# Both layer norms' row scaling moved from VectorE to ScalarE for five of eight batches

## The chip, the cores and the metric

The kernel runs on one core of a Trainium2 chip. The metric is the device time of one launch in microseconds (us), the median of several runs. Every time below is in us unless it is marked ns.

## The reference

One transformer layer with a skip connection around each half, on x of 4 batches x 512 tokens x 256 features:

```
x = x + tanh(g_xattn[0]) * attention(layernorm(x), ctx, ctx)   # 16 heads of 16, window of 64 keys each side
x = x + tanh(g_ffn[0])   * experts(layernorm(x))               # 8 experts, 2 chosen per token

layernorm(x) = (x - mean) / sqrt(var + 1e-5)
```

There is a projection with a bias after attention, and each expert is silu(x W1) * (x W2) times W3. What matters here is layernorm: it is made twice per batch, so eight times in all, each time for 4 tiles of 128 tokens x 256 features.

## The kernel before

The kernel is written engine by engine. A function `schedule()` writes out one list of steps by hand, and each of the five engines walks through this list and does its own part of each step; semaphores hold the engines together. So an engine's instructions stand in a fixed order, and a wait in one step holds all that the same engine has in later steps.

The list goes batch by batch. A batch has 16 steps `v` of attention (4 groups of 4 heads, 4 key tiles each). In one step TensorE makes the scores of two pairs of heads into the banks PK0 and PK1 (`score`, L1254 and L1259), ScalarE takes the exponential of each (L761), and TensorE multiplies by the values (`pv`, L1275) one step later. TensorE's scores of the next step wait until ScalarE has emptied the same bank. Spread between these steps stand:

- the next batch's score maxima (`smax`): TensorE makes a unit into one of two PS banks (L1212, L1219), VectorE reduces it (L932), and only then is the bank free again;
- preparing the batch after the next: `ln1` (statistics on VectorE, L893 to L898, then the power -0.5 on GpSimd, L652), `xn` (the normed rows XN, L902 to L908), `qturn` (TensorE transposes them, L1186, each tile waiting for its rows) and the splitting into three parts (L919 to L926);
- finishing the batch before: `yturn`/`ynorm` (L1285, L959, L960), projection and residual (L1315, L972), `ln2` (L979 to L984, power on GpSimd L681), `xn2` (the normed rows XN2, L991), `gturn` (transposes, L1303), a half-precision copy for the experts (ScalarE L775, VectorE L1048, GpSimd L687), the gate (L1315, L1052), the choice of two experts and their ranks (L1060 to L1117), and the sending of rows;
- scanning the expert weights for their maxima beside the first three batches (`wscan`, L996), and beside the fourth splitting them into a high half on ScalarE (`whigh`, L790) and a low half on VectorE (`wlow`, L1033), each needing the other's last.

Where the text speaks of stage 0, 1, 2 or 3, it means the stretch in which attention runs for batch 0, 1, 2 or 3. The row maxima of a batch end in `mrow`, `mturn` and a DMA into QS (L752), which the first scores of the next stage wait for. After stage 3 comes the experts' part, in which nothing is changed.

The normed rows are one VectorE instruction per tile, with mean and 1/deviation as operands that are read per partition. XN and XN2 are one buffer each, and TensorE reads them through the semaphores `xn_ready` and `xn2_ready`.

Of the kernel before, what the change touches and what calls it, by code (L numbers as in the profile page):

```python
# [28 lines left out]
ALU = mybir.AluOpType  # L29
ACT = mybir.ActivationFunctionType  # L30
AX = mybir.AxisListType

P = 128
B, T, D = 4, 512, 256
H, HD, WINDOW = 16, 16, 64
E, FI, TOPK = 8, 512, 2
NTOK = B * T
TPB = T // P
NT = NTOK // P
DB, FB = D // P, FI // P  # L40
# [226 lines left out]
def build(nc, x, ctx_in, ctx_t, g_xattn, g_ffn, wp, bp, wg, w1, w2, w3, cst, cstb, pad, ones, out, xs):  # L267
# [12 lines left out]
    with ExitStack() as stack:  # L280
        def sb(name, shape, dt=F32):
            return stack.enter_context(nc.sbuf_tensor(name, shape, dt))
# [4 lines left out]
        def sem(name):  # L287
            return stack.enter_context(nc.semaphore(name))

        CF, CB = sb("CF", [P, NCF]), sb("CB", [P, NCB], BF16)  # L290
        X = sb("X", [P, NT, D])
        C = sb("C", [P, 2, TPB, D])
        VA = sb("VA", [P, 2, TPB, H, 2 * HD])
        XN = sb("XN", [P, TPB, DB, HD, H // DB])
# [17 lines left out]
        ST1, MV = sb("ST1", [P, TPB, 6]), sb("MV", [P, B, TPB, 2])  # L312
        ST2, MV2 = sb("ST2", [P, TPB, 6]), sb("MV2", [P, TPB, 2])
        VE, RS, HALF = sb("VE", [P, 2, TPB]), sb("RS", [P, B, TPB]), sb("HALF", [P, TPB])
        VE2, RS2 = sb("VE2", [P, TPB]), sb("RS2", [P, TPB])
        GT = sb("GT", [P, 2])
        TG = sb("TG", [P, 2])
# [99 lines left out]
        parts_ready = [sem("k_parts_ready"), sem("q_parts_ready")]  # L417

        stack_in = [[sem("k_even_in"), sem("k_odd_in")], [sem("q_even_in"), sem("q_odd_in")]]
        first_in, ts_ready = sem("k_first_in"), sem("ts_ready")  # L420
        s_ready, max_taken = sem("s_ready"), sem("max_taken")
        mrow_ready = sem("mrow_ready")
# [297 lines left out]
        def _(act):  # L720
            for step in steps:
                kind = step[0]
                if kind in ("pturn", "gturn") and step[1] < B - 2:
                    act.wait_ge(pm_full, pm_use[step])
                    if step[2] == 1:
                        act.wait_ge(v_ready, step[1] + 3)
                    nc.scalar.activation(ts_of(step)[:, :, :, :], bank_of(step)[:, :].rearrange(
                        "p (t b q) -> p t b q", t=2, b=DB), ACT.Copy).then_inc(ts_ready, 1)
                if kind == "part1":
                    b, side = step[1:]  # L730
                    for half in range(2 if b else 0):
                        stacks_landed(act, b - 1, side, half)
# [110 lines left out]
        def _(dve):  # L843
# [3 lines left out]
            def chain(ins):  # L847

                done[0] += 1
                ins.then_inc(dve_step, 1)  # L850
                dve.wait_ge(dve_step, done[0])
# [35 lines left out]
            for step in steps:  # L887
# [11 lines left out]
                elif kind == "xn":  # L899
                    b = step[1]  # L900
                    dve.wait_ge(rstd_ready, b + 1)
                    chain(nc.vector.tensor_scalar(RS[:, b, :], RS[:, b, :], Q_SCALE, None, ALU.mult))  # L902
                    if b:
                        dve.wait_ge(q_turned, 4 * b)
                    for t in range(TPB):
# [79 lines left out]
                elif kind == "xn2":  # L985
                    b = step[1]
                    dve.wait_ge(rstd2_ready, b + 1)
                    if b >= 1:
                        dve.wait_ge(sent, 16 * TOPK * TPB * b)
                    for t in range(TPB):  # L990
                        nc.vector.tensor_scalar(XN2[:, t, :], X[:, 4 * b + t, :], MV2[:, t, 0:1],  # L991
                                                RS2[:, t:t + 1], ALU.subtract, ALU.mult).then_inc(xn2_ready, 1)
# [452 lines left out]
```

## Time and profile before

| what | value |
|---|---|
| median of 3 runs | 452.14 us (451.44 to 453.75) |
| profiled execution, its own time | 452.34 us |
| its span, from first to last instruction | 450.2 us |
| TensorE (PE) busy | 370.9 us, 82% of the span |
| VectorE (DVE) busy | 295.6 us, 66% |
| ScalarE (ACT) busy | 189.5 us, 42% |
| GpSimd (POOL) busy | 134.5 us, 30% |
| mean granted TensorE clock | 0.914 of full speed |

The profile's page gives each engine's busy time over the whole span, so it is an average over stages with different limits. The trace also gives each instruction's start, its duration, the idle time ahead of it with what ended that, and the chain of work that ended last.

### The profile page before, as it was taken

To read this page: it belongs to the slowest core of one execution; us is meant where nothing else is said; L and a number is where in the kernel's file an instruction comes from. 1 tells how busy PE (TensorE), PEld (TensorE's weight loads), DVE (VectorE), ACT (ScalarE), POOL (GpSimd) and SP (SyncE) were. 2 spreads that over 40 slices of the span, in tenths; PEclk is the share of its full clock that TensorE was granted. 3 is DMA by queue.
4 is the path that set the end of the run, shared out by engine and by line. 5 is a ranking of instruction groups with operands and counts; after the bars stand their busy time and mean duration, and the time that the engine had idled before them with its cause. 6 is when DMAs were issued, how large, how long until landed. Compare 5 with 4: busy or idle time off the path is not lost.

```text
span 450.2 us, 9872 instructions
## 1 busy us (share of the span) xinstructions
PE 370.9 (82%) x3287; PEld 201.5 (45%) x3288; DVE 295.6 (66%) x694; ACT 189.5 (42%) x322; POOL 134.5 (30%) x106
## 2 busy tenths in 40 slices
PE   2768898898978899679689830999999999999980
PEld 1234354455633566336344520345555544555540
DVE  5397787957899679956877999355444554455540
ACT  2000552363543536447777543144444444444430
POOL 1061070001218110330205536014443433434443
PEclk9985896999888999999788965799999999999997
DMA  5994599459317938110136936278977788778664
GB/s 172 241 270 130 156 379 353 116 143 391 127 41 243 261 78 274 40 65 0 48 91 194 403 121 178 52 133 147 145 138 135 134 130 147 129 132 140 117 105 47
DMA packets 103258, 71.41 MB, mean 159 GB/s; under 512 B 72159, under 2 KB 94495, under 8 KB 103199
## 3 DMA queue, kind: packets, MB, share of 16 engines
q1 hardware_dynamic: 88230, 57.90, 47.6%
q0 software_dynamic: 7728, 11.44, 13.8%
q10 hardware_dynamic: 7260, 1.55, 2.1%
q8 instruction: 23, 0.38, 0.4%
q14 instruction: 17, 0.14, 0.1%
HBM read 30.26 MB, written 13.42 MB: 97 GB/s over the span
## 4 chain that ended last, share of the span: by engine, by line
PE 52%; DVE 31%; DMA 7%; issue 3%; POOL 3%; SPq 2%; ACT 1%; POOLq 0%; ACTq 0%; DVEq 0%
PE PT L1340 12%; PE PS L1340 11%; DVE MX L932 6%; PE PY L1351 4%; PE PM L1351 3%; DVE MXW L996 3%; PE PK L1254 2%; PE PY L1161 2%; PE PS L1219 2%; PE PY L1275 2%; SPq L480 2%; PE PK L1259 2%; PE PY L1353 2%; PE PM L1353 2%; DMA QS<-MT 2%
## 5 line engine op out<-in xcount | busy, mean ns | idle before, releaser
L761 ACT ACTIVATE PR<-PK 128x384 f32<-128x384 f32 (+1 forms) x128 | 66.0, 542 | 78.9 <-PE PK L1259 78.5
L710 POOL DMA_INDIRECT out<-PR,XG x39 | 60.6, 1553 | 105.4 <-DMA out<-PR,XG 67.1
L932 DVE TENSOR_REDUCE MX<-PS 128x3 f32<-128x480 f32 (+1 forms) x84 | 47.9, 598 | 17.3 <-PE PS L1219 16.7
L1254 PE MATMUL PK<-CB 128*128 128x384 bf16 (+1 forms) x128 | 48.9, 382 | 4.9 <-DMA QS<-MT 2.7
L696 POOL DMA_INDIRECT xs<-XR,POS x32 | 35.4, 1107 | 47.6 <-DVE XR L1096 35.5
L1259 PE MATMUL PK<-QS,KS 99*128 99x192 bf16 (+1 forms) x256 | 48.9, 274 | 0.0
L814 ACT ACTIVATE VA<-VA 128x512 f16<-128x512 f32 x39 | 24.6, 630 | 56.8 <-DVE VA L1121 56.8
L1124 DVE TENSOR_TENSOR VA<-VA 128x512 f16<-128x512 f32 x39 | 27.0, 692 | 27.2 <-ACT VA L814 27.2
L1275 PE MATMUL PY<-PR,VA 128*32 128x192 f32 (+1 forms) x512 | 40.6, 385 | 0.9 <-ACT PR L761 0.9
L1121 DVE SCALAR_TENSOR_TENSOR VA<-PT,DOWN,VA 128x512 f32<-128x512 f32 x20 | 15.0, 751 | 28.7 <-PE PT L1340 28.7
L1259 PEld LDWEIGHTS PK<-QS,KS 99*128 99x128 bf16 x256 | 26.4, 103 | 14.6 <-issue 3.1
L1219 PE MATMUL PS<-KS,QS 96*32 96x160 bf16 (+2 forms) x896 | 32.8, 243 | 0.0
L996 DVE TENSOR_REDUCE MXW<-W1S 128x1 f32<-128x1024 f32 x24 | 28.5, 1207 | 5.0 <-DMA W1S<-w 4.9
L1212 PE MATMUL PS<-CB 128*128 128x96 bf16 (+2 forms) x168 | 23.1, 221 | 8.8 <-DVE MX L932 8.6
L1340 PE MATMUL PT<-W1S,PR 128*128 x120 | 30.0, 388 | 0.0
L1340 PE MATMUL PT<-KS,PR 128*128 x120 | 29.2, 379 | 0.0
L1121 DVE SCALAR_TENSOR_TENSOR VA<-PS,DOWN,VA 128x512 f32<-128x512 f32 x19 | 14.3, 751 | 21.6 <-PE PS L1340 21.6
L1340 PE MATMUL PS<-W1S,PR 128*128 x114 | 27.7, 379 | 0.0
L1340 PE MATMUL PS<-KS,PR 128*128 x114 | 27.7, 379 | 0.0
L1161 PE MATMUL PY<-CB 128*128 128x512 bf16 x35 | 14.5, 591 | 14.8 <-DMA xs<-XR,POS 11.7
L808 ACT ACTIVATE VA<-PT,DOWN 128x512 f32<-128x512 f32 x20 | 13.7, 686 | 27.4 <-PE PT L1340 27.4
L1254 PEld LDWEIGHTS PK<-CB 128*128 128x128 bf16 x128 | 13.2, 103 | 23.8 <-ACT PR L761 11.9
(208 smaller groups left out, 661.5 us busy)
## 6 DMA issues: line engine op xcount, KB each, us to landing
W1S<-w SPq DMA_DIRECT2D x27, 512.0 KB, 6.3
QS<-PART SPq DMA_DIRECT2D x42, 128.0 KB, 3.7
KS<-PART SPq DMA_DIRECT2D x36, 128.0 KB, 3.6
C<-w SPq DMA_DIRECT2D x8, 512.0 KB, 5.1
VA<-w SPq DMA_DIRECT2D x5, 512.0 KB, 8.8
X<-x SPq DMA_DIRECT2D x4, 512.0 KB, 9.2
W1S<-ctx_t SPq DMA_DIRECT2D x4, 512.0 KB, 5.9
C<-ctx_in SPq DMA_DIRECT2D x4, 512.0 KB, 7.5
```

Of the source, the lines that this page charges most:

```text
L696: pool.indirect_dma_start(xs[:, :], bass.IndirectOffsetOnAxis(POS[:, t, k:k + 1], 0), XR[:, t, k, :], None).then_inc(sent, 16)
L710: pool.indirect_dma_start(out[:, :], bass.IndirectOffsetOnAxis(XG[:, j, 0:1].bitcast(U32), 0), YO[:, j % 4, :], None, compute_op=ALU.add). ...
L761: nc.scalar.activation(PR[:, n % P_BUFS, 2 * pair:2 * pair + 2, 0:w], PK[pair][:, 0:2 * w].rearrange("p (h q) -> p h q", h=2), ACT.Exp).th ...
L932: nc.vector.tensor_reduce(MX[:, b % 2, t, heads.start:heads.stop:DB], max_bank(i)[0][:, 0:nh * BAND].rearrange("p (h c) -> p h c", h=nh), ...
L996: nc.vector.tensor_reduce(MXW[:, (i // E + 1) % 3, i % E:i % E + 1], WRAW[:, i % E], AX.X, ALU.max, apply_absolute_value=True).then_inc(w_ ...
L1121: nc.vector.scalar_tensor_tensor(out=HS[:, j % 2, :], in0=P2[j % 2][:, :], scalar=DOWN[:, 1:2], in1=SIL[:, j % 2, :], op0=ALU.mult, op1=AL ...
L1219: last = nc.tensor.matmul(s[QUAD * j:QUAD * (j + 1), h, c0:c1], QS[0:PARTS, b % 2, heads[h], q0:q0 + QUAD], KS[0:PARTS, b % 2, heads[h], l ...
L1254: nc.tensor.matmul(bank_, ident_b, CB[:, C_MT + c0:C_MT + c0 + w].unsqueeze(1).to_broadcast([P, 2, w]), start=True, stop=False, skip_group ...
L1259: last = nc.tensor.matmul(bank_[:, h, :], KS[0:ROWS, b % 2, hh, kt * P:(kt + 1) * P], QS[0:ROWS, b % 2, hh, lo:hi], start=False, stop=(h = ...
L1275: last = nc.tensor.matmul(PY[QUAD * h:QUAD * (h + 1), lo:hi], VA[:, b % 2, kt, heads_of(g)[h], :], PR[:, n % P_BUFS, h, 0:hi - lo], start= ...
L1340: last = nc.tensor.matmul(bank_[:, 0:n], turned[:, s, blk, :], WF[w][:, bass.ds(e * (2 * CHUNK) + t * CHUNK + blk * n, n)], start=(i == 0) ...
L1351: nc.tensor.matmul(both, turned[:, 0, blk, :], w[:, :, blk * D:(blk + 1) * D], start=(blk == 0), stop=False, skip_group_check=True)
```

## The change

`xn` of batches 2 and 3 and `xn2` of batches 0, 1 and 2 are made by ScalarE. VectorE keeps one small instruction on 4 columns, which makes the bias -mean/deviation (NB for `xn`, NB2 for `xn2`); ScalarE then makes the four tiles with its Identity function, with scale and bias read per partition. `xn` of batches 0 and 1 and `xn2` of batch 3 stay on VectorE. The waits on `q_turned` go to ScalarE with the work; those on `sent` stay on VectorE.

```diff
+        NB, NB2 = sb("NB", [P, TPB]), sb("NB2", [P, TPB])
...
+        shift_ready, shift2_ready = sem("shift_ready"), sem("shift2_ready")
...
-                if kind == "part1":
+                if kind == "xn" and step[1] >= 2:
+                    b = step[1]
+                    act.wait_ge(shift_ready, b - 1)
+                    act.wait_ge(q_turned, 4 * b)
+                    for t in range(TPB):
+                        nc.scalar.activation(
+                            XN[:, t, :, :, :], X[:, 4 * b + t, :].rearrange("p (h b c) -> p b c h", b=DB, h=H // DB),
+                            ACT.Identity, bias=NB[:, t:t + 1], scale=RS[:, b, t:t + 1]).then_inc(xn_ready, 1)
+                elif kind == "xn2" and step[1] < B - 1:
+                    b = step[1]
+                    act.wait_ge(shift2_ready, b + 1)
+                    for t in range(TPB):
+                        nc.scalar.activation(XN2[:, t, :], X[:, 4 * b + t, :], ACT.Identity, bias=NB2[:, t:t + 1],
+                                             scale=RS2[:, t:t + 1]).then_inc(xn2_ready, 1)
+                elif kind == "part1":
...
                     chain(nc.vector.tensor_scalar(RS[:, b, :], RS[:, b, :], Q_SCALE, None, ALU.mult))
+                    if b >= 2:
+                        nc.vector.scalar_tensor_tensor(out=NB[:, :], in0=MV[:, b, :, 0], scalar=-1.0, in1=RS[:, b, :],
+                                                       op0=ALU.mult, op1=ALU.mult).then_inc(shift_ready, 1)
+                        continue
...
                         dve.wait_ge(sent, 16 * TOPK * TPB * b)
+                    if b < B - 1:
+                        nc.vector.scalar_tensor_tensor(out=NB2[:, :], in0=MV2[:, :, 0], scalar=-1.0, in1=RS2[:, :],
+                                                       op0=ALU.mult, op1=ALU.mult).then_inc(shift2_ready, 1)
+                        continue
```

How it moves instructions is shown at three places; the line numbers after the change are those of the changed file. First ScalarE in stage 1, before the change, from the exponentials of step 5 to those of step 8: PR<-PK is an exponential, 512 or 2x192 columns wide, TS<-PT and C<-PT are copies of TensorE's transposes, and XR<-XN is the half-precision copy, which reads XN2 (its number is left out).

```order
L761 ACTIVATE PR<-PK 128x512 [waits k_ready]
L761 ACTIVATE PR<-PK 128x512 [waits k_ready,pv_done]
L761 ACTIVATE PR<-PK 128x512 [waits k_ready]
L727 ACTIVATE TS<-PT 128x512 [waits pm_full]
L775 ACTIVATE XR<-XN 128x4x256 [waits xn2_ready]
L727 ACTIVATE C<-PT 128x512 [waits v_ready,pm_full]
L775 ACTIVATE XR<-XN 128x4x256 [waits xn2_ready]
L761 ACTIVATE PR<-PK 128x2x192 [waits k_ready,pv_done]
L761 ACTIVATE PR<-PK 128x2x192 [waits k_ready]
L761 ACTIVATE PR<-PK 128x2x192 [waits k_ready,pv_done]
```

The same place on ScalarE after the change; L744 makes the rows of `xn2` of batch 0, L737 those of `xn` of batch 3.

```order
L778 ACTIVATE PR<-PK 128x512 [waits k_ready]
L744 ACTIVATE XN<-X,NB,RS 128x256 [waits shift2_ready]
L744 ACTIVATE XN<-X,NB,RS 128x256 x3
L778 ACTIVATE PR<-PK 128x512 [waits k_ready,pv_done]
L778 ACTIVATE PR<-PK 128x512 [waits k_ready]
L730 ACTIVATE TS<-PT 128x512 [waits pm_full]
L792 ACTIVATE XR<-XN 128x4x256 [waits xn2_ready]
L730 ACTIVATE C<-PT 128x512 [waits v_ready,pm_full]
L792 ACTIVATE XR<-XN 128x4x256 [waits xn2_ready]
L778 ACTIVATE PR<-PK 128x2x192 [waits k_ready,pv_done]
L778 ACTIVATE PR<-PK 128x2x192 [waits k_ready]
L737 ACTIVATE XN<-X,NB,RS 128x256 [waits q_turned,shift_ready]
```

The four row instructions of `xn2` now stand ahead of the exponentials of step 6, and those of `xn` ahead of the exponentials of step 8; each group waits for VectorE's small bias instruction. In stage 2 `xn2` of batch 1 stands in the same way ahead of step 6, and in stage 0 `xn` of batch 2 ahead of step 3. Next, VectorE in stage 1 before the change, from the end of `ynorm` (YN) over `xn2` and the maxima (MX) to the copy XR of L1048.

```order
L960 TENSOR_TENSOR YN<-PM,YR 128x4x4x16 [waits dve_step]
L991 TENSOR_SCALAR XN<-X,MV,RS 128x256 [waits rstd2_ready]
L991 TENSOR_SCALAR XN<-X,MV,RS 128x256 x3
L932 TENSOR_REDUCE MX<-PS 128x3 [waits s_ready] x2
L893 BN_STATS ST<-X 128x6 [waits x_in3]
L893 BN_STATS ST<-X 128x6 x3
L896 BN_AGGR MV<-ST 128x2 [waits dve_step]
L896 BN_AGGR MV<-ST 128x2 x3
L898 TENSOR_SCALAR VE<-MV 128x4 [waits dve_step]
L932 TENSOR_REDUCE MX<-PS 128x2 [waits s_ready]
L932 TENSOR_REDUCE MX<-PS 128x3 [waits s_ready]
L1048 SCALAR_TENSOR_TENSOR XR<-XN,XR 128x4x256 [waits xhigh_ready]
```

VectorE at that place after the change.

```order
L981 TENSOR_TENSOR YN<-PM,YR 128x4x4x16 [waits dve_step]
L1012 SCALAR_TENSOR_TENSOR NB<-MV,RS 128x4 [waits rstd2_ready]
L953 TENSOR_REDUCE MX<-PS 128x3 [waits s_ready] x2
L910 BN_STATS ST<-X 128x6 [waits x_in3]
L910 BN_STATS ST<-X 128x6 x3
L913 BN_AGGR MV<-ST 128x2 [waits dve_step]
L913 BN_AGGR MV<-ST 128x2 x3
L915 TENSOR_SCALAR VE<-MV 128x4 [waits dve_step]
L953 TENSOR_REDUCE MX<-PS 128x2 [waits s_ready]
L953 TENSOR_REDUCE MX<-PS 128x3 [waits s_ready]
L1073 SCALAR_TENSOR_TENSOR XR<-XN,XR 128x4x256 [waits xhigh_ready]
```

Four instructions on 256 columns have become one on 4 columns (NB here is NB2), and nothing else on VectorE has moved. Last, ScalarE in stage 3 before the change, from the exponentials of step 6 to those of step 8; W1S<-W1S,UP is a `whigh`.

```order
L761 ACTIVATE PR<-PK 128x512 [waits k_ready]
L790 ACTIVATE W1S<-W1S,UP 128x1024 [waits w_low]
L761 ACTIVATE PR<-PK 128x2x192 [waits k_ready,pv_done]
L761 ACTIVATE PR<-PK 128x2x192 [waits k_ready]
L775 ACTIVATE XR<-XN 128x4x256 [waits xn2_ready]
L790 ACTIVATE W1S<-W1S,UP 128x1024 [waits w_low]
L761 ACTIVATE PR<-PK 128x2x192 [waits k_ready,pv_done]
```

And after the change.

```order
L778 ACTIVATE PR<-PK 128x512 [waits k_ready]
L744 ACTIVATE XN<-X,NB,RS 128x256 [waits shift2_ready]
L744 ACTIVATE XN<-X,NB,RS 128x256 x3
L807 ACTIVATE W1S<-W1S,UP 128x1024 [waits w_low]
L778 ACTIVATE PR<-PK 128x2x192 [waits k_ready,pv_done]
L778 ACTIVATE PR<-PK 128x2x192 [waits k_ready]
L792 ACTIVATE XR<-XN 128x4x256 [waits xn2_ready]
L807 ACTIVATE W1S<-W1S,UP 128x1024 [waits w_low]
```

`xn2` of batch 2 now stands ahead of a `whigh` and of both exponentials of step 7. TensorE's order is the same before and after, and ScalarE's printed order holds the same two table loads.

## Rows read from the trace of the kernel before

**Rows 1.** The page: the chain that ended last, shares of the span by engine.

```profile
PE 52%; DVE 31%; DMA 7%; issue 3%; POOL 3%; SPq 2%; ACT 1%; POOLq 0%; ACTq 0%; DVEq 0%
```

**Rows 2.** Stretch, busy us of PE, PEld, DVE, ACT, POOL, then granted clock, DMA.

```profile
104.00:145.00 41.00, 34.08 (x414) 19.99 (x412) 36.69 (x105) 17.24 (x31) 13.63 (x13) 0.88 0.54 190
160.00:194.00 34.00, 27.49 (x397) 17.55 (x396) 29.67 (x86) 15.03 (x28) 9.17 (x10) 1.00 0.36 118
```

**Rows 3.** Chain in order of time, stages 0 to 3: start, length, what.

```profile
55.41 0.16 PE PK L1254
...
65.51 1.29 DVE RES L922 x2
...
169.05 1.39 DVE XN L991 x4
170.48 1.09 PE PT L1303 x8
...
175.50 0.19 DVE SC L1052
...
220.91 0.32 PE PK L1254
```

**Rows 4.** Groups of instructions by shape, ScalarE: count, busy us, mean ns.

```profile
L761 ACT ACTIVATE PR<-PK 128x512 f32<-128x512 f32 x64 | 36.3, 596 | 40.9 <-PE PK L1259 40.8
L761 ACT ACTIVATE PR<-PK 128x384 f32<-128x384 f32 x64 | 29.6, 489 | 38.1 <-PE PK L1259 37.7
L790 ACT ACTIVATE W1S<-W1S,UP 128x1024 f16<-128x1024 f32 x8 | 9.2, 1146 | 3.5 <-DVE W1S L1033 3.4
L821 ACT ACTIVATE YN<-PY,YN 128x256 f32<-128x256 f32 x20 | 9.2, 459 | 2.7 <-PE PY L1353 2.7
L775 ACT ACTIVATE XR<-XN 128x1024 f16<-128x1024 f32 x8 | 8.3, 1052 | 2.6 <-DVE XN L991 2.6
```

**Rows 5.** Timeline of stage 0: start, length, engine, line, what.

```profile
52.58 0.92 ACT L761 ACTIVATE PR<-PK 128x384 f32<-128x384 f32 x2 [0.17 <-PE PK L1259]
53.16 1.75 DVE L906 TENSOR_SCALAR XN<-X,MV,RS 128x256 f32<-128x256 f32 x4
```

**Rows 6.** Timeline of stage 1.

```profile
113.62 1.37 DVE L991 TENSOR_SCALAR XN<-X,MV,RS 128x256 f32<-128x256 f32 x4
117.26 0.39 PE L1219 MATMUL PS<-KS,QS 96*32 96x160 bf16 x12
118.92 1.22 DVE L1048 SCALAR_TENSOR_TENSOR XR<-XN,XR 128x1024 f16<-128x1024 f32 x1
122.35 0.17 DVE L902 TENSOR_SCALAR RS<-RS 128x4 f32<-128x4 f32 x1 [1.92 <-POOL RS L652]
122.56 1.75 DVE L906 TENSOR_SCALAR XN<-X,MV,RS 128x256 f32<-128x256 f32 x4
126.85 0.66 PE L1285 MATMUL PM<-CF,YS 128*128 128x128 f32 x4
128.89 0.25 DVE L959 RECIPROCAL YR<-PM 128x16 f32<-128x16 f32 x1
129.74 0.18 PE L1324 MATMUL PM<-AB,CB 128*128 128x32 bf16 x1 [2.24 <-DVE YN L960]
```

**Rows 7.** Timeline of stage 3.

```profile
217.30 1.15 ACT L790 ACTIVATE W1S<-W1S,UP 128x1024 f16<-128x1024 f32 x1 [1.62 <-DVE W1S L1033]
218.35 0.85 ACT L761 ACTIVATE PR<-PK 128x384 f32<-128x384 f32 x2
218.21 1.53 DVE L991 TENSOR_SCALAR XN<-X,MV,RS 128x256 f32<-128x256 f32 x4 [0.94 <-POOL RS L681]
219.80 1.12 PE L1303 MATMUL PT<-CF,XN 128*128 128x128 f32 x4 [2.99 <-DVE XN L991]
```

**Rows 8.** Busy us by stretch, with the granted TensorE clock (columns as in rows 2).

```profile
165.00:177.00 12.00, 10.86 (x173) 7.57 (x167) 11.31 (x27) 6.74 (x12) 2.92 (x3) 1.00 0.61 183
219.80:228.20 8.40, 8.40 (x45) 5.40 (x46) 6.13 (x6) 6.81 (x10) 1.03 (x1) 0.50 0.12 51
```

## Prediction, made before the changed kernel ran

> **What bounds the kernel now.** I read the page first, then busy time by stage, then the chain in order of time, then the timelines around the five moved places. The page's chain lies on TensorE for 52% and on VectorE for 31% of the span and on ScalarE for 1% [rows 1]. By stage it is clearer: in stage 1 VectorE is busy for 36.69 of 41.00 us and ScalarE for 17.24, in stage 2 for 29.67 of 34.00 and 15.03 [rows 2]. That looks like room for a trade of work. But what a moved step is worth depends on what waits for it, and the chain says that at four of the five places TensorE waits for the normed rows themselves:
>
> - Stage 0: the chain goes over the transposes of the rows to TensorE's scores at 55.41, and stays on TensorE until VectorE's L922 at 65.51 [rows 3]. VectorE is not on it there.
> - Stage 1: a mixture, worked out below.
> - Stage 2: the chain goes through the transposes at 170.48 and TensorE up to the copy of the gate's scores at 175.50 [rows 3].
> - Stage 3: TensorE stands idle for 2.99 us until `xn2` is there at 219.80 [rows 7].
>
> The expert part is not touched.
>
> **The cost of the rows on ScalarE.** VectorE makes four tiles of `xn2` in 1.37 us and of `xn` in 1.75 us [rows 6]. No row shows ScalarE with a scale and a bias read per partition on 256 columns from SBUF, so I build it. An exponential costs 596 ns at 512 columns and 489 at 384 [rows 4], so 0.836 ns per column. The half-precision copy L775 of 1024 columns from SBUF takes 1052 ns; for 256 columns that makes 1052 - 768 x 0.836 = 410 ns. L790 is the same shape with a scale read per partition and takes 1146, so this operand costs 94 ns: 504. The bias read per partition has no row; nearest is the scale's own 94, which I take for it: 598 ns. Two exponentials in a row take 0.92 us where two apart would take 0.98, and 0.85 in another pair [rows 5, 7]; against 2 x 0.489 this is an overlap of 0.06 to 0.13, so about 0.10. Four tiles then take 4 x 0.598 - 3 x 0.10 = 2.09 us.
>
> The Trainium skill, "ScalarE: Activation LUTs", on the instruction's throughput, says that an ACTIVATE with immediates takes 186 ns + 0.833 ns per column, that each operand of one value per partition adds about 93 ns, and that neighbours overlap by about 93 ns. The scale's 94 ns agrees. By this rule four tiles are 2.06 us and the whole sum stays at +2.0; if the bias were free, against the rule, it would be the +0.2 of the first rival. This rule speaks against the change, since each of the twenty moved tiles has two such operands.
>
> Bounds: below, the 459 ns of L821 (256 columns, one such operand, from PSUM) [rows 4] with the overlap: 1.54 us. Above, 598 without any overlap: 2.39 us. Ahead of the first tile stands VectorE's bias instruction on 4 columns, for which L902's 0.17 stands [rows 6], plus 0.03 of handover (L902 ends at 122.52, the next starts at 122.56): 0.20.
>
> So the last tile of `xn2` comes 0.20 + 2.09 - 1.37 = 0.92 us later after VectorE gets there, and that of `xn` 0.20 + 2.09 - 1.75 = 0.54 later.
>
> **The five places.**
>
> *Stage 0, `xn` of batch 2: +0.54.* TensorE transposes tile by tile and goes on with scores at 55.41; its last tile is 0.54 late. The exponentials of step 3, done at 52.58 to 53.50 before [rows 5], now stand behind the rows: the second is ready at 53.16 + 0.20 + 2.09 + 0.85 = 56.3, when TensorE, by then at 55.95 with the first pair, needs it for the second. It is hidden, just. VectorE has 1.55 us more room, but nothing there waits for VectorE until 65.51.
>
> *Stage 1, `xn2` of batch 0 and `xn` of batch 3: -0.5 together.* TensorE's transposes of the rows move by +0.92. The exponentials of step 6 start only behind the rows, at 113.62 + 0.20 + 2.09 = 115.9, and are through by 117.0, when TensorE, which then has just ended the transposes, comes for them one after the other; hidden too. VectorE is 1.2 us early, but the second unit of maxima of step 7, which TensorE ended at 117.65, now comes at 118.57; its reduction takes 0.66, so L1048 starts at 119.25 where it was 118.92 [rows 6]: VectorE's gain is gone, and 0.33 more. L1048 feeds GpSimd's copy and power, for which L902 waits (1.92 us idle), so that is +0.33 at L902, 122.68. From there the bias instruction (0.04 + 0.17 + 0.03 behind L902's own 0.17) and 2.09 us bring the last tile of `xn` to 125.18 instead of 124.31. From the last tile TensorE needed 3.20 us until its transposes of 126.85 ended at 127.51; now that is 128.38. VectorE, which had come to L959 only at 128.89 because it was behind, has 1.54 us less to do on the way and is now there in time. So L959 starts at 128.4: -0.49. From there to the DMA at the stage's end the chain is VectorE's, and the gain is kept.
>
> *Stage 2, `xn2` of batch 1: +0.92.* Same order as in stage 1, but no GpSimd wait behind it that could absorb anything: the transposes at 170.48 move by 0.92, TensorE is busy from there to the second gate, and SC at 175.50 moves with it. VectorE has 1.17 us more room and waits for it. After SC the chain is VectorE's again, so the lateness is kept.
>
> *Stage 3, `xn2` of batch 2: +1.05.* The rows end at 218.21 + 0.20 + 2.09 = 220.50. Behind them on ScalarE stands a `whigh`, which ran at 217.30 while VectorE was still waiting (1.05 until the next starts), then the exponential of step 7 (0.49) [rows 7]: its end comes at 220.50 - 0.10 + 1.05 + 0.49 = 221.95. TensorE wanted it at 220.91 [rows 3]. That is a new wait of about 0.3 behind transposes that are 0.7 late, 1.05 in all. `wlow` waits for this `whigh` and becomes about 1.5 late on VectorE, with the other splits behind it; ScalarE was idle for 1.62 us just ahead of this one [rows 7], so that there is some play, and I cost it at nothing beyond the 1.05.
>
> **The sum.** +0.54 - 0.49 + 0.92 + 1.05 = +2.0 us. Against the profiled execution's 452.34 that makes 454.4; that execution is 0.2 above the median of the runs, so the median goes from 452.14 to 454.1. With the lower bound of ScalarE's cost (four tiles 0.55 shorter) the terms are 0, -1.5, +0.37 and +0.5: -0.6, 451.5. With the upper one (0.30 longer) they are +0.84, +0.1, +1.22 and +1.35: +3.5, 455.7. What a measurement of this kernel can tell from no change is about 0.5%, 2.3 us, so the forecast lies just inside "no difference".
>
> **Rivals.**
>
> *The bias operand is free.* Then four tiles take 1.71 us, and the terms are +0.16, -1.2, +0.54 and +0.67: +0.2, 452.3. For it: L821 with one operand is 45 ns below what I would build for it from SBUF. Against it: the scale's 94.
>
> *VectorE's relief counts in full.* If ScalarE's rows were never later than VectorE's, stages 1 and 2 would keep what VectorE no longer does: 1.17 + 1.54 + 1.17 = 3.9, with nothing lost in stages 0 and 3: 448.2. For it: VectorE is the fullest engine of both stages and the chain's longest holder there. Against it: ScalarE would have to make a tile in under 0.3 us, and no row of 256 columns is below 459 ns.
>
> *Slower by more: TensorE's clock.* After the idle 2.99 us in stage 3 the clock granted from 219.80 to 228.20 is 0.50, its lower level of 1.2 GHz, with TensorE busy for all 8.40 us [rows 8]; the same work at the level of 2.4 GHz takes half, so such a stretch costs 4.2 us. The change makes this idle time longer and puts a new wait, of about 1.1 us, ahead of the transposes in stage 2, where the clock is 1.00 now. If half such a stretch is added in one of the two places, 2.1 us come on top of the 2.0: 456.2. It decides once the clock in stage 2 behind `xn2` falls below 1.00. Against it: the new wait is about a third of the one in stage 3.
>
> *The change does not do what it says.* A table load for Identity between the exponentials would cost much more, but the order has none; I give this nothing.
>
> **Chances.** My forecast 0.52, its own range 453.2 to 455.2; free bias 0.18; full relief 0.13; the clock 0.17. Slower by over 0.5% (above 454.4): the clock's share and a third of the forecast's, 0.34. Faster (below 449.9): full relief and a little of the free bias, 0.15. Within 0.5%: 0.51. The range of 8 in 10 takes in both bounds of the operand's cost and reaches toward the other two, 450.4 to 456.4.
>
> **What the profile would show.** ScalarE's row instruction at about 0.60 us and four in 2.1 right for the cost, at 0.46 wrong. In stage 2 the time between VectorE's bias instruction and the second SC about 0.9 longer than between L991's start and SC (169.05 to 175.50, 6.45 us [rows 3]). In stage 1 TensorE's idle time ahead of L1324, 2.24 before [rows 6], down to about 0.9, since VectorE no longer comes late to L959. In stage 3 a new wait of TensorE for the exponential of step 7. Wrong would be the prediction if the clock's low stretches move, or if the score maxima behind the rows came no later than before.

## The result and the profile after: slower by 1.65%

| what | before | after |
|---|---|---|
| median of 4 runs | 452.10 us | 459.31 us (457.61 to 460.94) |
| ratio, with its 95% interval | | 1.0165 [1.0128, 1.0203] |
| profiled execution, its own time and span | 452.34, 450.2 us | 460.94, 458.7 us |
| mean granted TensorE clock | 0.914 | 0.912 |
| VectorE busy | 295.6 us | 290.2 us |
| ScalarE busy | 189.5 us | 200.1 us |

The kernel became 7.2 us slower, where +2.0 was forecast, and the time lies outside the range. In a later series, beside before again, it came out the same: 459.8 against 452.05, ratio 1.0166 [1.0129, 1.0203].

The page after, with busy time by engine and then the chain that ended last (the chain answers to [rows 1]):

```profile
PE 370.8 (81%) x3283; PEld 200.9 (44%) x3288; DVE 290.2 (63%) x679; ACT 200.1 (44%) x342; POOL 135.0 (29%) x106
...
PE 53%; DVE 25%; DMA 7%; issue 4%; ACT 3%; POOL 3%; SPq 2%; POOLq 0%; ACTq 0%; DVEq 0%
```

VectorE was relieved, by 5.4 us busy and from 31% to 25% of the chain, and the end came later all the same. ScalarE got 10.6 us for it, and its share of the chain went from 1% to 3%.

Where the time went, by stretches between starts of VectorE instructions in the two profiled executions (ln1 is the first statistics instruction of batch 2, MT the copy that ends a stage's `mturn`, the rows are VectorE's first instruction of `xn2`):

| stretch | holds | before | after | difference | forecast |
|---|---|---|---|---|---|
| ln1 to MT | stage 0, `xn` b 2 | 38.24 | 40.03 | +1.79 | +0.54 |
| MT to MT | stage 1, `xn2` b 0, `xn` b 3 | 55.78 | 58.99 | +3.21 | -0.49 |
| MT to MT | stage 2, `xn2` b 1 | 49.90 | 50.15 | +0.25 | +0.92 |
| MT to rows of batch 2 | start of stage 3 | 24.47 | 24.48 | +0.01 | 0 |
| rows of batch 2 to rows of batch 3 | stage 3, `xn2` b 2 | 39.06 | 41.57 | +2.51 | +1.05 |
| rows of batch 3 to the last send | | 19.74 | 19.74 | 0 | 0 |

The loss is in stages 0, 1 and 3, and most of all where I forecast a gain. The differences sum to 7.8 us of the spans' 8.5. One such stretch is a single execution. In experiments that leave a stage alone it varied too: stage 0 from 35.78 to 38.43, stage 1 from 55.25 to 57.76, the last row but one from 39.02 to 40.42. A difference of one stretch is therefore a hint until a second kernel repeats it. The sum of stages 0 and 1 varies less: 93.31, 93.49 and 94.02 us in three kernels whose code there is that of before, and 99.02 and 98.26 in the two profiled executions of the kernel after.

The groups by shape show the first cause (count, busy us, mean ns of one, idle time before them):

```profile
L744 ACT ACTIVATE XN<-X,NB,RS 128x256 f32<-128x256 f32 x12 | 6.2, 589 | 9.2 <-DVE NB L1012 9.2
L737 ACT ACTIVATE XN<-X,NB,RS 128x256 f32<-128x256 f32 x8 | 6.0, 823 | 3.8 <-DVE NB L921 3.8
```

A tile of `xn2` takes 589 ns, where I had built 598. A tile of `xn` takes 823, although engine, function, operands and size are the same. Only the order in which X is read differs: `xn` reads it through `p (h b c) -> p b c h`, so that neighbours in the read lie 32 elements apart.

Stage 0 after, as a timeline (start, length, engine, line, what, and the wait ahead of it). It answers to [rows 5]:

```profile
53.48 3.02 ACT L737 ACTIVATE XN<-X,NB,RS 128x256 f32<-128x256 f32 x4 [1.23 <-DVE NB L921]
54.46 0.41 PE L1211 MATMUL PT<-CF,XN 128*128 128x128 f32 x2 [1.08 <-ACT XN L737]
55.10 0.44 PE L1211 MATMUL PT<-CF,XN 128*128 128x128 f32 x2 [0.24 <-ACT XN L737]
55.83 0.44 PE L1211 MATMUL PT<-CF,XN 128*128 128x128 f32 x2 [0.28 <-ACT XN L737]
56.41 0.84 ACT L778 ACTIVATE PR<-PK 128x384 f32<-128x384 f32 x2
56.56 0.44 PE L1211 MATMUL PT<-CF,XN 128*128 128x128 f32 x2 [0.29 <-ACT XN L737]
...
57.11 0.33 PE L1284 MATMUL PK<-QS,KS 99*128 99x192 bf16 x2
...
57.60 0.52 PE L1284 MATMUL PK<-QS,KS 99*128 99x192 bf16 x2
```

Four tiles take 3.02 us where VectorE took 1.75 [rows 5]. TensorE transposes a tile in 0.44 and then waits 0.24 to 0.29 for the next, so ScalarE's pace is TensorE's pace. Right behind, the scores' matmuls take longer: a pair of them took 0.33 us at 57.11, and the next pair 0.52 at 57.60. The windows show why (stretch, then busy us of PE, PEld, DVE, ACT, POOL, granted clock, DMA), of before:

```profile
57.00:61.00 4.00, 4.00 (x74) 2.48 (x73) 3.53 (x7) 1.96 (x4) 2.72 (x2) 1.00 1.00 354
128.50:132.50 4.00, 2.76 (x34) 1.61 (x38) 3.25 (x16) 2.14 (x5) 0.00 (x0) 0.70 0.36 102
```

And of after:

```profile
57.00:61.00 4.00, 4.00 (x34) 1.73 (x35) 0.30 (x1) 2.43 (x5) 2.43 (x2) 0.57 1.03 385
128.50:132.50 4.00, 4.00 (x46) 2.31 (x46) 1.45 (x3) 3.90 (x8) 0.00 (x0) 0.57 0.14 40
```

In both stretches after, TensorE is busy for all 4.00 us at a granted clock of 0.57, mostly its lower level of 1.2 GHz (0.50), and in the first it does 34 matmuls where it did 74. Before, the second stretch had a low clock too (0.70), but TensorE was busy for only 2.76 us of it. The mean clock over the span is the same (0.914 and 0.912). What changed is where the low stretches fall. That a low stretch is new at one place does not tell what it costs, since one elsewhere may be gone. Stage 0 as a whole, before and after, and in between a stretch of before:

```profile
49.82:88.06 38.24, 33.65 (x505) 18.70 (x506) 31.85 (x61) 16.75 (x32) 8.99 (x5) 0.91 0.87 282
69.00:76.00 7.00, 6.60 (x69) 3.62 (x70) 4.51 (x9) 1.19 (x2) 0.00 (x0) 0.54 1.05 384
49.94:89.97 40.03, 33.91 (x503) 18.51 (x498) 30.31 (x58) 19.63 (x35) 9.00 (x5) 0.91 0.81 270
```

Over stage 0 the granted clock is 0.91 in both. Before has its low stretch from 69 to 76, with TensorE busy for 6.60 of 7.00 us; after has one at 57 to 61 and a shorter one behind 74. Over stage 1 it is 0.91 in both as well.

Stage 1 after, from VectorE's `xn` bias to the sums of `ynorm`, on TensorE, VectorE and ScalarE, answers to [rows 6] (L919 scales 1/deviation, as L902 did before; the bias instruction L921 follows it):

```profile
124.72 0.17 DVE L919 TENSOR_SCALAR RS<-RS 128x4 f32<-128x4 f32 x1 [1.46 <-POOL RS L655]
125.12 2.97 ACT L737 ACTIVATE XN<-X,NB,RS 128x256 f32<-128x256 f32 x4 [2.53 <-DVE NB L921]
126.08 0.41 PE L1211 MATMUL PT<-CF,XN 128*128 128x128 f32 x2 [1.27 <-ACT XN L737]
...
128.14 0.44 PE L1211 MATMUL PT<-CF,XN 128*128 128x128 f32 x2 [0.28 <-ACT XN L737]
...
129.88 0.66 DVE L953 TENSOR_REDUCE MX<-PS 128x3 f32<-128x480 f32 x1 [1.25 <-PE PS L1244]
...
132.04 0.81 PE L1310 MATMUL PM<-CF,YS 128*128 128x128 f32 x4
132.88 0.26 DVE L980 RECIPROCAL YR<-PM 128x16 f32<-128x16 f32 x1 [0.70 <-PE PM L1310]
...
133.75 0.18 PE L1349 MATMUL PM<-AB,CB 128*128 128x32 bf16 x1 [0.90 <-DVE YN L981]
```

VectorE, which the change freed, now waits: 1.25 us for the maxima's matmuls and 0.70 for `yturn`, both made at the low clock. The idle time ahead of the ranks' L1349 did fall to the forecast 0.90, from 2.24 [rows 6], but L980 stands 8.16 us behind L919, where L959 stood 6.54 behind L902 [rows 6]: 1.62 lost where 0.8 was to be gained.

Stage 3 after answers to [rows 7]:

```profile
223.59 0.16 DVE L1012 SCALAR_TENSOR_TENSOR NB<-MV,RS 128x4 f32<-128x4 f32 x1 [0.94 <-POOL RS L684]
223.79 2.07 ACT L744 ACTIVATE XN<-X,NB,RS 128x256 f32<-128x256 f32 x4 [2.73 <-DVE NB L1012]
225.77 1.13 ACT L807 ACTIVATE W1S<-W1S,UP 128x1024 f16<-128x1024 f32 x1
225.92 1.12 PE L1328 MATMUL PT<-CF,XN 128*128 128x128 f32 x4 [3.73 <-ACT XN L744]
226.81 0.84 ACT L778 ACTIVATE PR<-PK 128x384 f32<-128x384 f32 x2
226.94 1.28 DVE L1058 SCALAR_TENSOR_TENSOR W1S<-W1S,UP 128x1024 f16<-128x1024 f32 x1 [3.18 <-ACT W1S L807]
...
227.33 0.50 PE L1279 MATMUL PK<-CB 128*128 128x384 bf16 x1 [0.30 <-ACT PR L778]
```

TensorE's new wait for the exponential of step 7 is there, 0.30 as forecast. But the `whigh` that ran beside VectorE's wait before now starts only at 225.77, and VectorE stands still for 3.18 us until it is done.

### The profile page after: what moved, and what is told of

Its sections match the earlier page's. It is cut to its first block, busy times and chain, and to the rows that moved or that the text cites. A ratio compares the mean times of both kernels' runs of the same rounds, so it can differ in the third digit from the quotient of the medians.

```text
span 458.7 us, 9873 instructions
## 1 busy us (share of the span) xinstructions
PE 370.8 (81%) x3283; PEld 200.9 (44%) x3288; DVE 290.2 (63%) x679; ACT 200.1 (44%) x342; POOL 135.0 (29%) x106
## 4 chain that ended last, share of the span: by engine, by line
PE 53%; DVE 25%; DMA 7%; issue 4%; ACT 3%; POOL 3%; SPq 2%; POOLq 0%; ACTq 0%; DVEq 0%
PE PT L1365 12%; PE PS L1365 11%; DVE MX L953 4%; PE PY L1376 4%; PE PM L1376 3%; PE PK L1279 3%; PE PS L1244 3%; PE PY L1300 3%; DVE MXW L1021 2%; PE PK L1284 2%; SPq L483 2%; PE PY L1378 2%; PE PM L1378 2%; DMA QS<-MT 2%; DVE PART L947 1%
## 5 line engine op out<-in xcount | busy, mean ns | idle before, releaser
L1186 PE MATMUL PY<-CB 128*128 128x512 bf16 x33 | 13.1, 563 | 14.0 <-DMA xs<-XR,POS 10.4
```

## Experiments

All ratios are to the kernel before on the same chip, with the 95% interval; a ratio is not exactly the quotient of the two medians (457.04 against 452.56 below is 1.010 by the medians). Each trace is one execution of its kernel. In the kernels below the batches whose rows ScalarE makes are two tuples, so that an edit is one line: in the kernel after, ON_ACT (for `xn`) is (2, 3) and ON_ACT2 (for `xn2`) is (0, 1, 2).

**Each norm alone.**

```diff
+ON_ACT, ON_ACT2 = (2, 3), ()
```

> Only the first norm's rows (xn of batches 2 and 3) stand on ScalarE; the second norm's are back on VectorE. Theory A (the first norm's rows read X in a scattered order, and ScalarE pays 234 ns a tile for it, 823 against 589 ns): these two places carry most of the loss, 455 to 457 us, with about +1.8 at the end of stage 0 and +2 or more in stage 1 behind L902. Theory B (all places lose alike through the exponentials queued behind the rows): two of five places, so 455 at most. Theory C (the second norm's three places carry it, since TensorE waits for all four tiles there): about 452.5.

```diff
+ON_ACT, ON_ACT2 = (), (0, 1, 2)
```

> Only the second norm's rows (xn2 of batches 0, 1 and 2) stand on ScalarE. Theory A: the terms of the prediction for these places, about +0.3, +0.9 and +0.8 with whatever the end of stage 3 adds: 453.5 to 455. Theory C: 457 or more. If the two groups of places are independent, this loss and that of the run with the first norm alone add up to 7.2 us.

Measured: `xn` alone 457.04, ratio 1.0135 [1.0049, 1.0220]; `xn2` alone 454.95, ratio 1.0062 [1.0024, 1.0101]. Against 452.56 that is +4.5 and +2.4 by the medians, together about the whole loss of 7.2. The larger part seems to come from the eight tiles of `xn`, which I had priced at about nothing (+0.54 and its share of -0.49); the two intervals overlap, so the times alone do not prove it. In the first kernel stage 0 takes 40.39 us and stage 1 58.52 (before: 38.24 and 55.78); in the second, 38.43 and 56.09, and the stretch of stage 3 takes 41.45 against 39.02 in the first.

**X read straight.** ScalarE's `xn` reads X in its own order, which leaves out the order of the features in batches 2 and 3.

```diff
-    XN[:, t, :, :, :], X[:, 4 * b + t, :].rearrange("p (h b c) -> p b c h", b=DB, h=H // DB),
+    XN[:, t, :, :, :], X[:, 4 * b + t, :].rearrange("p (b c h) -> p b c h", b=DB, h=H // DB),
```

> As the changed kernel, but ScalarE reads X for the first norm straight instead of in the scattered order, so the features of batches 2 and 3 stand in another order there and the output of the attention of these batches is not the reference's. Theory A: the row instruction of the first norm falls from 823 to about 590 ns, the last tile comes 0.9 us earlier in stages 0 and 1, and the time falls by 2 to 3 us to about 456.5. Rival: the 823 ns come from the write or the operands, they stay, and so does 459.3; or they fall and the time stays, since the low stretches of TensorE's clock decide.

Measured: 456.62 against 452.56, ratio 1.0093 [1.0063, 1.0123]. The group of this kernel:

```profile
L738 ACT ACTIVATE XN<-X,NB,RS 128x256 f32<-128x256 f32 x8 | 4.2, 589 | 3.8 <-DVE NB L922 3.8
```

The tile costs 589 ns, exactly that of `xn2`: the other 234 ns are the order of the read. TensorE's eight transposes now follow one single wait, without gaps, in stage 0:

```profile
54.37 1.82 PE L1212 MATMUL PT<-CF,XN 128*128 128x128 f32 x8 [0.85 <-ACT XN L738]
```

The clock is 1.00 in 57 to 61 and in 128.5 to 132.5. Stages 0 and 1 take 38.94 and 55.35 us, +0.70 and -0.43 to before, where my sum had +0.54 and -0.49. What keeps this execution long are stage 2, with 51.91 instead of 49.90, and the stretch of stage 3, with 41.50 instead of 39.06. In stage 2 a stretch of low clock stands at 185 to 193 that neither before nor after has, and that came again at this place in the kernel with both causes away, below. I have no row that says why it came. Both executions are long ones of their kernels (459.14 and 457.20 us, where the medians are 456.62 and 454.12), so the low stretch in stage 2 need not be in the others.

**TensorE kept busy between the tiles.** The kernel after, with matmuls on constants whose results nobody reads, ahead of `qturn` and between its tiles, for batches 2 and 3.

```diff
+                    if b in ON_ACT:
+                        pe.wait_ge(pm_free, last_use[0])
+                        keep_warm(4, PM)
...
+                        if b in ON_ACT and t:
+                            keep_warm(1, PM)
```

> As the changed kernel, but TensorE fills its waits at the first norm's tiles of batches 2 and 3 with matmuls whose result nobody reads: 4 of 512 columns ahead of the first tile and 1 ahead of each of the others. If the idle time between tiles is what brings the clock down behind them, the stretches 57 to 61 and 129 to 133 us are at 1.0 and the time falls by 1.5 to 2.5 us, to 457. If the tiles' own time is all, it stays at 459.3 or becomes 0.5 us longer.

Measured: 456.19 against 453.84, ratio 1.0077 [1.0042, 1.0111], where the kernel after has 1.0165. The rows of ScalarE are as slow as in after; only TensorE's waits are filled. The same two windows of this kernel:

```profile
57.00:61.00 4.00, 4.00 (x61) 2.33 (x61) 1.27 (x2) 2.92 (x6) 2.48 (x2) 1.00 1.01 373
128.50:132.50 4.00, 2.84 (x44) 1.57 (x44) 3.29 (x14) 2.26 (x5) 0.00 (x0) 1.00 0.35 99
```

The clock is back at 1.00 in both, and stages 0 and 1 take 37.43 and 55.72 us, no longer than before. By the ratios 0.9% of the time, about 4 us (1.7 to 6.3 by the two intervals), came back by work that computes nothing. So the clock has a part in the loss.

How large a part is not shown. This trace is the fastest of its kernel's ten executions (453.25 us, the median is 456.19), and its clock is 1.00 over the whole of stage 0, so that the low stretch which before has at 69 to 76 is gone too. Two kernels without any such matmuls also have 1.00 over stage 0, and take 35.78 us there with the code of before and 35.68 with shared rows. Compared at the same clock, stage 0 comes out by the tiles' lateness and little more:

| stage 0, us | rows of VectorE | `xn` of batch 2 on ScalarE, X read straight | the same, X in the order of the features |
|---|---|---|---|
| granted clock 0.91 to 0.92 | 38.24, 38.24, 38.25, 38.43 | 38.94, 38.92 | 40.03, 40.11, 40.39, 39.99 |
| granted clock 1.00 | 35.78 | | 37.43 (waits filled) |

In the order of the features the stage is 1.6 to 2.2 us longer at the lower clock and 1.65 at 1.00, and the last tile alone is 1.47 late. The estimate that 4 us at 0.57 do the work of 2.3, so that a low stretch costs 1.7, leaves out what another low stretch, now gone, had cost; in stage 0 at most 0.7 us are left for the clock. In stage 1 more is left, below.

**Both causes away.** X read straight and the waits filled, in one kernel (it leaves out the order of the features, as above).

> The changed kernel with both suspected causes taken away: ScalarE reads X straight (as in the run with the plain read, so the output of two batches' attention is not the reference's), and TensorE fills its waits at these tiles. If scattered read and low clock are all that the prediction lacked, what is left is its own sum, +2.0: about 454, ratio 1.004 to 1.006. If it is as slow as the run with the filled waits alone (ratio 1.008), the tile's own time cost little.

Measured: 454.12 against 452.85, ratio 1.0037 [1.0010, 1.0063], which is +1.7 us (0.5 to 2.9). The forecast +2.0 lies in that interval, and the change is slower than before even so. It does not confirm the forecast's terms: stages 0 and 1 came to +0.68 and -0.26 in this trace, but stage 1 has a granted clock of 0.97 there against 0.91 before, and the stretch of stage 3 takes 41.01, +1.95 where the term was +1.05. The same matmuls in the kernel before, where VectorE makes the rows, tell what they cost by themselves:

> The kernel before, with the rows on VectorE, and the same matmuls that nobody reads ahead of and between the tiles of batches 2 and 3 on TensorE. If they only make up for the idle time that the change brings, nothing is gained here: level with before or up to 1 us slower, since they lie on TensorE's path in stage 0. If they keep the clock up for the stretch behind as well (68 to 76 and 119 to 124 us are low before), 1 to 2 us faster.

Measured: 453.79 against 452.05, ratio 1.0032 [1.0011, 1.0054]. Here they gave nothing back, which fits that their gain above hangs on the change's waits. They are a loss where there is no such wait to fill, and up to 1.4 us of the +1.7 may be theirs. Nor do they keep the clock up wherever they stand: in this trace it is 0.57 from 128.5 to 132.5.

**One place at a time.** Three kernels, each with a single place moved.

```diff
+ON_ACT, ON_ACT2 = (2,), ()
```

> Only xn of batch 2 (stage 0) stands on ScalarE. By the tile's 823 ns alone its four tiles take about 3.0 us, the last one 0.2 + 3.0 - 1.75 = 1.45 us later, so 453.9. If TensorE's waits between the tiles also bring a low stretch of its clock into the part that TensorE bounds (57 to 61 us, which is low in the changed kernel and not before), it is about +2: 454.5. If stage 0's lateness were absorbed later, 452.5.

```diff
+ON_ACT, ON_ACT2 = (3,), ()
```

> Only xn of batch 3 (stage 1) stands on ScalarE. From the tiles alone: the last tile 1.45 us later, against 0.5 us that VectorE comes too late before: about +1.0, 453.5. If the waits between tiles also lower the clock right behind them (129 to 133 us in the changed kernel), +2.5 to +3: 455.

```diff
+ON_ACT, ON_ACT2 = (), (2,)
```

> Only xn2 of batch 2 (stage 3) stands on ScalarE. By the prediction's term +1.05: 453.5. By what the run with the second norm alone shows from the bias instruction to the last batch's rows, +2.4: 454.9, with the splits of the weights behind it late by more than the scores.

Measured against 453.84: `xn` of batch 2 alone 456.83, 1.0053 [1.0017, 1.0090]; `xn` of batch 3 alone 455.69, 1.0039 [1.0006, 1.0072]; `xn2` of batch 2 alone 453.91, 1.0016 [0.9988, 1.0045]. Stage 0 takes 39.99 us in the first, against 37.24 and 35.78 in the two that leave it alone. Stage 1 takes 58.52 in the second, against 57.76 and 57.53; these two leave it alone and are still 2 us above the 55.78 of before. In the second the clock is low ahead of the tiles already:

```profile
118.00:129.00 11.00, 10.27 (x95) 5.68 (x95) 5.89 (x30) 7.19 (x14) 2.03 (x2) 0.53 0.08 22
122.28 2.76 PE L1212 MATMUL PT<-CF,XN 128*128 128x128 f32 x8 [0.68 <-ACT XN L738]
```

The transposes themselves run at the low clock there, with one wait of 0.68 ahead of them and none between. In stage 1, then, short waits are not the only thing that comes before a low stretch.

The stretch of stage 3 takes 42.16 in the third, against 40.03 and 40.42 in the others. The times place `xn` of either batch as a loss; the third time tells nothing.

**The split ahead of the rows.** Only `xn2` of batch 2 on ScalarE, with its four instructions behind that step's `whigh` instead of ahead of it.

```diff
-                    act.wait_ge(shift2_ready, b + 1)
-                    for t in range(TPB):
-                        nc.scalar.activation(XN2[:, t, :], X[:, 4 * b + t, :], ACT.Identity, bias=NB2[:, t:t + 1],
+                    held.append(step[1])
...
+                    while held:
+                        b = held.pop()
+                        act.wait_ge(shift2_ready, 1)
+                        for t in range(TPB):
+                            nc.scalar.activation(XN2[:, t, :], X[:, 4 * b + t, :], ACT.Identity,
```

> Only xn2 of batch 2 (stage 3) on ScalarE, as in the run of that place alone, but its four rows stand behind the high half's split of the same step and no longer ahead of it. If the +2.4 us from the bias instruction to the last batch's rows came from the split held behind ScalarE's wait, about +1 is left (from the rows' lateness), 40.1 us where the kernel before has 39.1 and the run of the place alone 42.2. If it came from the place of the clock's low stretches or from the loads, it stays above 41.

Measured: 452.7 against 452.85, ratio 1.0007 [0.9977, 1.0036]. ScalarE and VectorE at that place:

```profile
217.76 1.15 ACT L805 ACTIVATE W1S<-W1S,UP 128x1024 f16<-128x1024 f32 x1 [1.62 <-DVE W1S L1062]
218.87 2.08 ACT L811 ACTIVATE XN<-X,NB,RS 128x256 f32<-128x256 f32 x4
218.94 1.28 DVE L1062 SCALAR_TENSOR_TENSOR W1S<-W1S,UP 128x1024 f16<-128x1024 f32 x1
```

The same rows with the split held behind them, in the kernel that moves `xn2` of batch 2 alone:

```profile
218.22 2.07 ACT L745 ACTIVATE XN<-X,NB,RS 128x256 f32<-128x256 f32 x4 [2.73 <-DVE NB L1013]
220.19 1.14 ACT L808 ACTIVATE W1S<-W1S,UP 128x1024 f16<-128x1024 f32 x1
```

The split runs while ScalarE has nothing else to do, and VectorE's `wlow` follows at once. The stretch from the bias to the last batch's rows takes 39.23 us. In the six kernels that make this batch's rows wholly on ScalarE and hold the split it takes 40.32 to 42.16 (mean 41.34), in the five that leave the place alone 39.02 to 40.42 (mean 39.57). So late rows with the split held behind them cost about 1.8 us together. With the order turned nothing of it is seen, not even the lateness of the rows, for which I had expected about 1; that is one trace, and the five that leave the place alone differ by 1.4 among themselves. The times don't separate the two orders (1.0007 against 1.0016, with overlapping intervals), so this rests on the traces.

**Shared rows.** In the first kernel VectorE makes the bias and two tiles of `xn2` and ScalarE the other two, with `xn` on VectorE. In the second, at all five places, VectorE makes three tiles and ScalarE the fourth.

```diff
-                    for t in range(TPB):
+                    for t in range(2, TPB):
```

> The second norm's rows are shared: VectorE makes the bias and tiles 0 and 1, ScalarE tiles 2 and 3 at the same time; the first norm stays on VectorE. The last tile then comes 0.17 + 0.03 + 1.1 = 1.3 us behind the start where VectorE alone needed 1.37. If lateness of the last tile is what costs, this is level with the kernel before (451.5 to 452.5); if the exponentials held behind ScalarE's wait cost by themselves, it is slower, 453 or more.

```diff
-                    for t in range(TPB):
+                    for t in range(3, TPB):
```

> All five places share their rows: VectorE makes the bias and tiles 0 to 2, ScalarE tile 3 at the same time. VectorE then needs 0.17 + 3/4 of its old time, so the last tile comes 0.17 to 0.27 us earlier than before in each place, and no place is later. If lateness of the rows is all, 0.5 to 1.5 us faster than before; a measurement can hardly tell that from no change. If a move to ScalarE costs by itself (the exponentials held behind a wait), slower than before.

> Shared rows and the matmuls that nobody reads together. If both effects are real and independent, this is the fastest of the four: 1 to 3 us faster than before.

Measured: 452.02 against 452.56, 1.0014 [0.9982, 1.0046]; 452.06 against 452.05, 1.0000 [0.9974, 1.0026]; and with the filled waits 452.43, 1.0004 [0.9979, 1.0029]. When the rows are no later than before, the loss is gone, but no gain takes its place. The relief was small here, though: VectorE is busy for 294.3 us in the first two kernels against 295.6 before, and 1.3 us would hardly show in intervals of this width. None of these versions is faster than the kernel before.

**The kernel after once more.**

> The changed kernel itself, on the same chip as these runs: +5 to +8 us against before, as at first. It gives the distance from which the runs with filled waits are to be read.

Measured: 1.0166 [1.0129, 1.0203], as told above. In its trace the clock is 0.63 in 57 to 61 and 0.60 in 128.5 to 132.5, so both low stretches come again at the same places.

## Why the prediction was wrong

*The direction was right.* I argued that rows made on ScalarE come later, that TensorE waits for them, and that VectorE's relief would buy little. Slower is what came. That it would be plainly slower I had not said: the forecast put 0.51 on a difference within 0.5%. The relief of 5.4 us bought nothing that outweighed the lateness; what it would buy without any lateness no run shows, since the kernels with shared rows relieve VectorE by only 1.3.

*The cost of `xn2` was right.* 589 ns measured against 598 built, four in 2.07 us against 2.09. The bias operand is not free: the rival of the free bias would have needed about 504. The full relief fell with the time itself.

*The cost of `xn` is the step that failed first.* The term built its price from rows that read straight, and the text took the same 598 ns for a tile that reads X in another order. It is 823; the last tile of `xn` comes 0.20 + 3.02 - 1.75 = 1.47 us later, where +0.54 stood. VectorE's own rows held a hint: its tiles of `xn` are slower than those of `xn2`, with 1.75 against 1.37 for four in stage 1 [rows 6] and 1.53 in stage 3 [rows 7], and engine, operation and shape are the same. I had both numbers and used them only for VectorE.

The Trainium skill, "SBUF — State Buffer", section "Specifications (TRN2)", says that memory lines are 16 bytes and that each step to a new line costs. A read in steps of 32 elements of 4 bytes takes a new line for every element, so this rule spoke against pricing `xn` like `xn2`. The trace agrees with its direction on both engines: +234 ns on ScalarE, and 499 against 425 ns on VectorE by the groups of before. No run here tried a step between 1 and 32, and none changed the read order on VectorE.

*Stage 1, the term of -0.49, failed.* In the kernel after it was +3.21, and +2.37 in its second trace: the later rows, and behind them a stretch of low clock in which TensorE, not VectorE, is the bound. The sum held VectorE as the bound from L959 on and never asked what TensorE would do. With X read straight the stage measured -0.43, and -0.26 in the kernel with both causes away. That is near the term, but partly by luck: both traces have a granted clock of 0.97 over stage 1, where before has 0.91, and stage 1 varies by 2.5 us between kernels that leave it alone.

*Stage 0, the term of +0.54, failed by the price of the tile alone.* With the price that it assumed, that is with X read straight, it measured +0.70 and +0.68; with 823 ns a tile it was +1.79, of which 1.47 are the last tile's lateness.

*The clock was named, but in the wrong place.* My rival looked for it in stages 2 and 3, where the waits for `xn2` are long, and priced it at 2.1. New low stretches came in stages 0 and 1, behind waits of 0.22 to 1.27 us that I had treated as small change. The prediction had named this as a sign that it would be wrong: low stretches that move. In stage 2, where I said that it decides, the clock stayed at 1.00, and over 217 to 235 in stage 3 it is 0.72 in both kernels:

```profile
164.00:199.00 35.00, 27.62 (x396) 17.75 (x394) 28.38 (x82) 16.75 (x32) 8.81 (x9) 1.00 0.38 125
```

*Stage 2 was right.* From the bias instruction at 173.54 to SC at 180.87 is 7.33 us against 6.45 [rows 3], +0.88 where +0.92 was forecast. The chain after shows the rows on ScalarE on its way:

```profile
173.54 0.16 DVE NB L1012
...
174.23 1.58 ACT XN L744 x3
175.85 1.09 PE PT L1328 x8
...
180.87 0.18 DVE SC L1077
```

That the stage as a whole grew by 0.25 only is the transfer at its start, which took 3.56 us on the chain after and 4.20 before.

*Stage 3 was too small, by 0.7 to 1.5.* "I cost it at nothing beyond the 1.05" was wrong. The `whigh` behind ScalarE's wait starts 2.18 us after the bias instruction instead of 0.9 before VectorE's first row, and `wlow`, the next splits and the loads behind them move with it. ScalarE's idle time of 1.62 ahead of that `whigh` [rows 7] was no play: it was the wait for `wlow`, one link of the very loop that became late.

*The size of the miss.* Stages 0 and 1 together came out 5.0 us above before (4.2 in the second trace), where the forecast had +0.05, and the kernel with both causes away leaves 0.42; so the two causes make 3.8 to 4.6 by the traces. By the ratios they make 1.3% (0.8 to 1.7%), 5.8 us. Stage 3 adds 0.7 to 1.5 beyond its term (+1.8 by the means above, +2.5 in the trace of after, where +1.05 stood). The read order alone took back 0.7% and the filled waits alone 0.9%, but both together only 1.3%, since the straight read also takes the short waits away; each of these has an interval of about half a per cent to either side. How the first part is divided between lateness and clock is argued, not shown. By lateness alone stage 0 should lose 1.5, and stage 1 about 0.4 (the -0.49 with tiles 0.93 later); that leaves 2 to 3 us, nearly all in stage 1, for where the low stretches fall; but two kernels that leave stage 1 alone are 1.8 and 2.0 above before there (57.53 and 57.76), so that part of it can be the spread.

Still open is the placing of the low clock. Low stretches move between kernels that share the code of a stage, as in stage 2 with X read straight, in stage 1 with only one place moved and in stage 0, where the code of before ran at 0.91 and at 1.00; I can't derive where they fall.

## What to carry to other kernels

Price a moved operation with the access pattern that it will have, not only with its engine, function and size; if the engine that has it now is slower with one pattern than with another, the new one may be more so. Before an engine is given work that starts with a wait, look at what stands behind it in that engine's order: what ran for free in the gap will be late by the wait and the work. Where TensorE follows a producer tile by tile, several short waits can bring a stretch of low clock behind them; before it is given a price, compare the whole stage at the same granted clock, since another low stretch may have gone. And the share of time that an engine is busy did not tell here whether relief for it is worth anything.

## What the runs showed of the hardware

- ScalarE with scale and bias per partition, 128x256 from SBUF in float32: 589 ns read straight, 815 to 826 read in steps of 32 elements (means of the groups in the six traces that make whole batches so), and 856 to 864 for a single such tile made while VectorE makes the other three. At the same place in the kernel the order of the read adds 234 ns, 0.9 ns per column.
- VectorE doing the same arithmetic with the same two orders: 425 and 499 ns.
- TensorE was granted 0.57 over 57 to 61 us behind four waits of 1.08, 0.24, 0.28 and 0.29 us. In stage 0 this came in every trace that makes `xn` of batch 2 wholly on ScalarE in the order of the features and leaves the waits empty (0.57, 0.63, 0.64 and 0.69), and in none of the other twelve (1.00). It kept 1.00 there when one wait of 0.85 stood ahead of the same eight transposes, and when matmuls on constants filled the gaps.
- In stage 1 three such traces have 0.57 to 0.61 over 128.5 to 132.5 behind waits of 1.27 to 2.27, 0.22 to 0.23, 0.28 and 0.28 us, and a fourth has 0.53 over 118 to 129, from before the transposes on.
- The same code of stage 0 took 38.24 us at a granted clock of 0.91 and 35.78 at 1.00.
